# Relation products on column halves in the scores stage; PSUM-resident terms and one K/V product in the heads stage of a four-layer graph network

## The chip, the cores and the metric

One core of one Trainium2 chip runs the whole program as one launch. The metric is the device time in microseconds (us) of one execution; the time before is the median of three runs.

## What is computed

Four graph layers follow each other on 100,000 nodes with 64 features, each as `x = x + layer(relu(layernorm(x)))`. The change touches two of them. In the first (a typed graph transformer over 50,000 edges), every edge needs a logit from the query of its target and the key of its source, through one of eight 64x64 relation matrices:

```
qW = jnp.einsum('nd,rde->rne', q, rel_att)
t_edge = qW[etype, dst]
score = jnp.sum(t_edge * k[src], axis=-1)
```

In the last (four heads of 16 features), edges are grouped by target:

```
score = jnp.sum(k[src] * q[dst], axis=-1)
score = jnp.exp(jnp.clip(score / SCALE, -5.0, 5.0))
wv = jax.ops.segment_sum(v[src] * score[..., None], dst, num_segments=n)
z = jax.ops.segment_sum(score, dst, num_segments=n)
wv = wv / (z[..., None] + 1.0)
o = wv.reshape(n, OH) @ Wo + bo
h = feats @ Wf + bf + o
ln = (h - mu) * jax.lax.rsqrt(var + LN_EPS) * gamma + beta
return h + ln
```

## The kernel before

The program runs stages one after the other, each a block of its own that ends with a barrier: tables, dense, scores, softmax, attend, difference, propagate, mlp, heads. The edge stages walk over 98 groups of 512 edges (NG, GE). Each engine runs its own loop over the groups; a group passes through several turns of the loop (`st` is the newest group, `st.back(k)` the one that came in k turns ago), and semaphores order the engines among each other. Inside an engine the order is that of the code: an instruction that waits holds all that stand behind it. Buffers mostly come in threes (U).

**Scores** (line 855 on). GpSimd (POOL) issues four indirect gathers of source rows per group, and for 50 late groups four more for the target rows. VectorE (DVE) normalises the rows (L156, L160, L185, L195, L199), lays them out by node type (L993), masks the queries by relation into `qx` (L954, four times), and multiplies the relation products with the keys (L980, `prod`). TensorE (PE) per turn: 16 transposes (L1048), four transposes of `prod` (L1056), the queries (L1062), the four relation products, all accumulated into the 64 partitions of `ps_r` (L1068), and keys and values in one product `ps_kv` (L1074). Each f32 product runs as two passes, so that the four relation products are eight. ScalarE (ACT) copies `ps_kv` to SBUF (L1014: rows 0 to 63 are keys, 64 to 127 values), the transposed rows in two halves (L1008), squares (L172), sums `prod` over the features (L1027, four times an activation and the reading of its accumulator), and takes the root (L190) for which the reciprocal (L195) on DVE waits.

**Heads** (line 1862 on). POOL issues per group four indirect gathers (L1385) and four indirect scatters of result rows (L1910), in one queue. PE per turn: the output products `ps_h` (L2050, L2052: eight products, for the group of three turns ago), the transposes of the gathered rows (L2060), the head sums `ps_s` (L2065), then Q, K and V, each a product with 64 columns of weights (L2069, L2072, L2074). DVE per turn: the weighted values `wz` (L1940), the key-query product (L1945), a scan over the edges for the segment sums (L1950, `wv`), a scan that spreads the target rows (L1959, `xb`), the sum of squares (L185), the clip (L1967), the reciprocal of the norm (L195), then alternately the layernorm (L1970, L1979, L1988) and the division by the segment sum: a first reciprocal from ACT as exp(-ln(z+1)), improved by a Newton step (L1975, L1983), and its product (L1993). ACT: squares for the norm (L2006), copies and biases (L2010, L2028, L2036), logarithms and exponentials (L2013, L2017, L2021, L2024, L2032). `wz`, `rz`, `tz` and `rn` lie in SBUF; DVE's products and scans read two tensors each:

```
v.tensor_tensor(wz[i][0:D, :], vt[i][:, :], wz[i][0:D, :], ALU.mult).then_inc(wz_done, 1)
...
v.tensor_tensor_scan(wv[i][:, ::-1], same[i][:, ::-1], wz[i][:, ::-1],
                     0.0 if c.first() else wv[(i - 1) % U][:, 0:1],
                     ALU.mult, ALU.add).then_inc(wv_done, 1)
```

Of the kernel before, what the change touches and what calls it, by code (L numbers as in the profile page):

```python
# [348 lines left out]
def tables(nc, e, dst_row, chunk_id, edge_id, src_idx, dst_idx, node_type, consts, weights):  # L349
# [5 lines left out]
    with ExitStack() as ctx:  # L355
# [30 lines left out]
        with nc.Block() as block:  # L386
# [468 lines left out]
def scores(nc, e):  # L855
# [4 lines left out]
    with ExitStack() as ctx:  # L860
# [29 lines left out]
        with nc.Block() as block:  # L890
# [56 lines left out]
            def _(v):  # L947
                def body(st):
# [1231 lines left out]
```

## Time and profile before

| | |
|---|---|
| median of three runs | 5600.74 us (5594.84 to 5606.01) |
| profiled execution, its own time | 5609.01 us |
| its span in the profile | 5607.2 us |
| mean granted TensorE clock | 0.814 of full speed |
| busy share of the span | PE 77%, DVE 78%, ACT 43%, POOL 61% |

A profile shows one execution. An engine's busy time is the union of its instructions; a row of the timeline gives start and duration of an instruction (or of several of one kind that follow each other) from the span's start, and in brackets how long the engine stood idle before it and whose work ended that. The busy shares are means over nine stages with different limits, so that the stages have to be read one by one. PEld is the loading of weights, which runs beside PE. A POOL row covers the issue of a transfer, not its movement.

### The profile page before, as it was taken

How to read it: one execution, taken by the hardware profiler on the slowest of the kernel's cores; microseconds unless marked ns; L12 is line 12 of the kernel's file. 1: busy time of each engine (PE TensorE's matmuls, PEld its weight loads, DVE VectorE, ACT ScalarE, POOL GpSimd, SP SyncE). 2: the span in 40 equal slices, each digit the busy share in tenths (PEclk: the TensorE clock that was granted, in tenths of full speed). 3: DMA queues.
4: the chain of work that ended last, by engine and by line, in shares of the span. 5: the costliest groups of instructions: out<-in, count | busy, mean ns of one | idle time of the engine just before them, and what ended most of it. 6: DMA issues, size and time to landing. Idle time of an engine off the chain costs nothing. (4 is left out here: it accounts for less than half of the span.)

```text
span 5607.2 us, 71337 instructions
## 1 busy us (share of the span) xinstructions
PE 4322.4 (77%) x17616; PEld 2452.3 (44%) x17681; DVE 4400.0 (78%) x7837; ACT 2421.0 (43%) x7859; POOL 3429.4 (61%) x3159
## 2 busy tenths in 40 slices
PE   0577777699999969999766656666888777778886
PEld 0455555444444435666555532222333344344443
DVE  5788888788888879999888856666888666666665
ACT  0687878544444424555444422222333333333333
POOL 1666667576666720000277767776777577777776
PEclk9999999899999989999855555556999777777666
DMA  9433346444444429999644434554766322222221
GB/s 356 144 120 114 119 139 166 116 94 91 91 92 91 93 49 274 286 286 285 191 102 101 102 90 118 119 121 119 177 175 173 101 66 64 64 65 65 61 62 35
DMA packets 833416, 725.10 MB, mean 129 GB/s; under 512 B 535904, under 2 KB 543010, under 8 KB 832880
## 3 DMA queue, kind: packets, MB, share of 16 engines
q1 hardware_dynamic: 534000, 513.27, 31.8%
q0 software_dynamic: 101440, 90.01, 9.2%
q10 hardware_dynamic: 197568, 117.25, 6.8%
q8 instruction: 149, 2.44, 0.2%
q14 instruction: 259, 2.12, 0.1%
HBM read 450.28 MB, written 273.76 MB: 129 GB/s over the span
## 5 line engine op out<-in xcount | busy, mean ns | idle before, releaser
L1385 POOL DMA_INDIRECT df_hs<-u,keep_idx x392 | 394.5, 1006 | 821.4 <-POOLq L246 702.2
L899 POOL DMA_INDIRECT sc_xg<-t,keep_gather x392 | 439.7, 1122 | 255.2 <-issue 107.9
L805 POOL DMA_INDIRECT t<-keep_ptr_pay,keep_scat_ptr x392 | 404.5, 1032 | 300.0 <-POOLq L246 123.7
L1385 POOL DMA_INDIRECT hd_gat<-u,keep_idx x392 | 480.1, 1225 | 148.5 <-issue 112.6
L1910 POOL DMA_INDIRECT out_x<-hd_x,keep_scat_out x392 | 454.4, 1159 | 137.7 <-issue 117.4
L1385 POOL DMA_INDIRECT pr_gat<-sd,keep_idxsd x392 | 419.5, 1070 | 134.6 <-issue 119.3
L1385 POOL DMA_INDIRECT ml_gat<-u,keep_idx x392 | 399.4, 1019 | 145.1 <-issue 119.3
L1374 PE MATMUL at_ps_m<-at_vx,keep_msg_twice 128*128 128x512 f32 x784 | 361.3, 604 | 22.8 <-DVE at_vx L1265 22.8
L1068 PE MATMUL sc_ps_r<-sc_qx,keep_weights 128*64 128x512 f32 x784 | 357.5, 598 | 1.3 <-DVE sc_prod L980 1.3
L682 ACT ACTIVATE den_dh<-den_dc,den_dn_rstd 128x64 f32<-128x64 f32 x1176 | 300.9, 335 | 103.1 <-DVE den_dn_rstd L232 102.9
L2050 PE MATMUL hd_ps_h<-keep_weights,hd_xb 128*128 128x128 f32 x784 | 245.4, 413 | 127.3 <-DVE hd_wn L1993 127.3
L1265 DVE SCALAR_TENSOR_TENSOR at_vx<-at_et,keep_consts,at_v 128x512 f32<-128x512 int32 x392 | 296.5, 758 | 10.0 <-DMA at_et<-in_etype_row 10.0
L2050 PEld LDWEIGHTS hd_ps_h<-keep_weights,hd_xb 128*128 128x128 f32 x784 | 194.6, 305 | 245.3 <-DVE hd_wn L1993 206.6
L2010 ACT COPY hd_ht<-hd_ps_t 64x512 f32<-64x512 f32 x98 | 56.8, 579 | 533.9 <-PE hd_ps_t L2060 533.9
L768 PE MATMUL den_ps_dh<-keep_weights,den_dh3t 128*128 128x256 f32 x784 | 236.0, 430 | 64.4 <-DVE den_df L662 64.4
L1545 PE MATMUL df_ps_p<-keep_weights,df_prod 64*128 64x64 f32 x784 | 189.8, 421 | 119.5 <-ACT df_junk_p L1528 119.5
L1014 ACT COPY sc_kv<-sc_ps_kv 128x512 f32<-128x512 f32 x98 | 57.5, 586 | 511.4 <-PE sc_ps_kv L1074 511.4
L954 DVE SCALAR_TENSOR_TENSOR sc_qx<-sc_et,keep_consts,sc_ps_q 128x512 f32<-128x512 int32 x392 | 273.2, 737 | 6.0 <-PE sc_ps_r L1068 5.9
L223 DVE TENSOR_REDUCE den_dn_ss<-den_dn_sq 128x8 f32<-128x512 f32 x294 | 195.3, 665 | 94.6 <-ACT den_dn_sq L218 94.6
L1684 PE MATMUL pr_ps_t<-keep_consts,pr_gm 128*64 128x128 f32 x392 | 104.0, 421 | 206.8 <-DVE pr_gm L1647 205.1
L820 POOL DMA_INDIRECT den_xd<-t,keep_gather x192 | 203.7, 1061 | 91.6 <-issue 53.0
L906 POOL DMA_INDIRECT sc_xg<-t,keep_gather x200 | 216.1, 1081 | 61.0 <-issue 47.3
(311 smaller groups left out, 12237.0 us busy)
## 6 DMA issues: line engine op xcount, KB each, us to landing
u<-den_dh SPq DMA_DIRECT2D x196, 256.0 KB
t<-tab_row ACTq DMA_DIRECT2D x98, 272.0 KB, 11.2
tab_x<-in_x SPq DMA_DIRECT2D x98, 256.0 KB
den_dx<-in_x SPq DMA_DIRECT2D x98, 256.0 KB
out_x<-den_dx SPq DMA_DIRECT2D x98, 256.0 KB
sc_et<-in_etype_row SPq DMA_DIRECT2D x98, 256.0 KB
at_v<-vt SPq DMA_DIRECT2D x196, 128.0 KB
at_et<-in_etype_row SPq DMA_DIRECT2D x98, 256.0 KB
```

What stands on the lines that cost most here:

```text
L682: m = a.activation(h[b.s][:, j, :], cent[:, j, :], ACT.Relu, scale=n.rstd[:, j:j + 1])
L768: m = pe.matmul(self.ps_h[:, 2 * c:2 * c + 2, :, :], self.h3t[:, c * P:(c + 1) * P], e.W["wf2"], start=False, stop=(c % 2 == 1), skip_grou ...
L805: pool.indirect_dma_start(pairs, bass.IndirectOffsetOnAxis(ap=e.scat_ptr[:, c:c + 1], axis=0), e.ptr_pay[:, c, :], None, bounds_check=NP * ...
L899: pool.indirect_dma_start(xg[i][:, u, :], None, e.T0, bass.IndirectOffsetOnAxis(ap=e.gather0[:, b.n, u:u + 1], axis=0), bounds_check=NP - ...
L906: pool.indirect_dma_start(xg[i][:, TU + u, :], None, e.T0, bass.IndirectOffsetOnAxis(ap=e.gather0[:, b.n, TU + u:TU + u + 1], axis=0), bou ...
L954: return v.scalar_tensor_tensor(out=qx[:, r, :], in0=et[b.s][:, :], scalar=e.C["rels"][:, r:r + 1], in1=ps_q[:, :], op0=ALU.is_equal, op1= ...
L1068: m = pe.matmul(ps_r[:, :], e.W["att"][:, r * D:(r + 1) * D], qx[:, r, :], start=(r == 0), stop=(r == 3))
L1265: return v.scalar_tensor_tensor(out=vx[st.s][:, r, :], in0=et[st.s][:, :], scalar=e.C["rels"][:, r:r + 1], in1=vin[st.s][:, :], op0=ALU.is ...
L1374: m = pe.matmul(ps_m[d.s][:, :], e.msg_twice[:, r, :, :].rearrange("p a f -> p (a f)"), vx[d.s][:, r, :], start=(r == 0), stop=(r == 3))
L1385: pool.indirect_dma_start(gat[i][:, u, :], None, table, bass.IndirectOffsetOnAxis(ap=idx_all[:, c:c + 1], axis=0), bounds_check=rows - 1, ...
L1910: pool.indirect_dma_start(e.out, bass.IndirectOffsetOnAxis(ap=e.scat_out[:, c:c + 1], axis=0), x4[i][:, u, :], None, bounds_check=NP - 1, ...
L2050: pe.matmul(ps_h[i][:, u, :], xb[i][:, u * P:(u + 1) * P], e.W["wfx"], start=(u == 0), stop=False, skip_group_check=True)
```

## The change

In scores, the relation products 0 and 1 go to partitions 0 to 63 of `ps_r`, products 2 and 3 to partitions 64 to 127, issued in the order 0, 2, 1, 3; the two halves are added later by the sum over `prod`, which has 128 rows now. For it the keys are needed on both halves, so ACT copies them twice (`kk`), and the values by themselves. In heads, `wz` (the exponentials, one buffer in place of three), the first reciprocal `rz` and the Newton term `rn` lie in PSUM; K and V come from one product with 128 columns of weights; the squares are summed by ACT (four activations with accumulator) and the norm's inverse root comes from ACT's exponential, so that a reduction and a reciprocal leave DVE. `ps_h` goes from three buffers to two. Numerators and segment sums change halves.

```diff
@@ -510,6 +511,9 @@
+link(v.tensor_copy(e.wkv[:, 0:D], e.W["wk"]))
+link(v.tensor_copy(e.wkv[:, D:P], e.W["wv"]))
+link(v.tensor_copy(e.bv_up[D:P, :], e.W["bv"][0:D, :]))
@@ -868,14 +872,15 @@
-kv = [s.sb(f"kv{i}", [P, GE]) for i in range(U)]
-prod = s.sb("prod", [D, GE])
-lsum = s.sb("lsum", [P, TU, D])
+kv = [s.sb(f"v{i}", [D, GE]) for i in range(U)]
+kk = [s.sb(f"kk{i}", [P, GE]) for i in range(U)]
+prod = s.sb("prod", [P, GE])
+lsum = s.sb("lsum", [P, TU, P])
...
-ps_q, ps_kv, ps_r, ps_l = s.ps("q", [P, GE]), s.ps("kv", [P, GE]), s.ps("r", [D, GE]), s.ps("l", [P, TU, D])
+ps_q, ps_kv, ps_r, ps_l = s.ps("q", [P, GE]), s.ps("kv", [P, GE]), s.ps("r", [P, GE]), s.ps("l", [P, TU, P])
@@ -929,7 +934,7 @@
-        sp.dma_start(e.VT[:, bass.ds(b.n * GE, GE)], kv[b.s][D:P, :]).then_inc(v_out[b.s], 16)
+        sp.dma_start(e.VT[:, bass.ds(b.n * GE, GE)], kv[b.s][:, :]).then_inc(v_out[b.s], 16)
@@ -977,7 +982,7 @@
-        v.tensor_tensor(prod[:, :], ps_r[:, :], kv[g.s][0:D, :], ALU.mult).then_inc(prod_done, 1)
+        v.tensor_tensor(prod[:, :], ps_r[:, :], kk[g.s][:, :], ALU.mult).then_inc(prod_done, 1)
@@ -1011,7 +1016,9 @@
-        a.copy(kv[b.s][:, :], ps_kv[:, :]).then_inc(kv_kept, 1)
+        a.copy(kk[b.s][0:D, :], ps_kv[0:D, :])
+        a.copy(kk[b.s][D:P, :], ps_kv[0:D, :])
+        a.copy(kv[b.s][:, :], ps_kv[D:P, :]).then_inc(kv_kept, 1)
@@ -1053,7 +1060,7 @@
-            m = pe.transpose(ps_l[:, u, :], prod[:, u * P:(u + 1) * P], e.C["ident"][0:D, 0:D])
+            m = pe.transpose(ps_l[:, u, :], prod[:, u * P:(u + 1) * P], e.C["ident"])
@@ -1064,8 +1071,10 @@
-        for r in range(4):
-            m = pe.matmul(ps_r[:, :], e.W["att"][:, r * D:(r + 1) * D], qx[:, r, :], start=(r == 0), stop=(r == 3))
+        for r in (0, 2, 1, 3):
+            half = ps_r[(r // 2) * D:(r // 2) * D + D, :]
+            m = pe.matmul(half, e.W["att"][:, r * D:(r + 1) * D], qx[:, r, :], start=(r % 2 == 0), stop=(r % 2 == 1),
+                          skip_group_check=True)
@@ -1872,25 +1881,26 @@
-vt = [s.sb(f"vt{i}", [D, GE]) for i in range(U)]
+vt = [s.sb(f"vt{i}", [P, GE]) for i in range(U)]
...
-wz = [s.sb(f"wz{i}", [P, GE]) for i in range(U)]
...
-rz = s.sb("rz", [P, GE])
-tz = s.sb("tz", [P, GE])
-rn = s.sb("rn", [D, GE])
...
+tz = s.sb("tz", [D, GE])
...
-ps_t, ps_q, ps_k, ps_v, ps_s = s.ps("t", [D, GE]), s.ps("q", [D, GE]), s.ps("k", [D, GE]), s.ps("v", [D, GE]), s.ps("s", [P, GE])
-ps_h = [s.ps(f"h{i}", [P, TU, 2 * D]) for i in range(U)]
+ps_t, ps_q, ps_kv, ps_s = s.ps("t", [D, GE]), s.ps("q", [D, GE]), s.ps("kv", [P, GE]), s.ps("s", [P, GE])
+ps_k, ps_v = ps_kv[0:D, :], ps_kv[D:P, :]
+wz, inv = s.ps("wz", [P, GE]), s.ps("inv", [P, GE])
+rz, rn = inv[0:D, :], inv[D:P, :]
+H = 2
+ps_h = [s.ps(f"h{i}", [P, TU, 2 * D]) for i in range(H)]
@@ -1932,22 +1942,22 @@
-    ch = Chain(v, nrm.chain, g, 3)
+    ch = Chain(v, nrm.chain, g, 2)
...
-        v.tensor_tensor(wz[i][0:D, :], vt[i][:, :], wz[i][0:D, :], ALU.mult).then_inc(wz_done, 1)
-    if b.on():
-        v.wait_ge(k_ready, b.n + 1)
+        v.tensor_tensor(wz[D:P, :], vt[i][D:P, :], wz[D:P, :], ALU.mult).then_inc(wz_done, 1)
+    if b.on():
+        v.wait_ge(kv_ready, b.n + 1)
...
-        v.scalar_tensor_tensor(out=prod[:, :], in0=ps_k[:, :], scalar=e.W["bk"][0:D, :], in1=qt[b.s][:, :],
+        v.scalar_tensor_tensor(out=prod[:, :], in0=ps_k, scalar=e.W["bk"][0:D, :], in1=qt[b.s][:, :],
...
-        v.tensor_tensor_scan(wv[i][:, ::-1], same[i][:, ::-1], wz[i][:, ::-1],
+        v.tensor_tensor_scan(wv[i][:, ::-1], same[i][:, ::-1], wz[:, ::-1],
@@ -1959,20 +1969,19 @@
-    if g.on():
-        nrm.sumsq(v, g)
...
-        nrm.recip(v, ch, g)
-        ch.put(v.tensor_tensor(f1[:, :, :], ps_h[g.s][:, :, 0:D], nrm.over(nrm.rstd), ALU.mult))
+        v.wait_ge(nrm.rooted, g.n + 1)
+        wait(v, x4_done, g.n)
+        ch.put(v.tensor_tensor(f1[:, :, :], ps_h[g.n % H][:, :, 0:D], nrm.over(nrm.rstd), ALU.mult))
...
-        v.scalar_tensor_tensor(out=tz[D:P, :], in0=wv[i][D:P, :], scalar=1.0, in1=rz[D:P, :],
+        v.scalar_tensor_tensor(out=tz[:, :], in0=wv[i][0:D, :], scalar=1.0, in1=rz,
@@ -1980,17 +1989,17 @@
-        v.scalar_tensor_tensor(out=rn[:, :], in0=tz[D:P, :], scalar=-2.0, in1=rz[D:P, :],
+        v.scalar_tensor_tensor(out=rn, in0=tz[:, :], scalar=-2.0, in1=rz,
...
-        v.tensor_tensor(x4[g.s][:, :, :], f1[:, :, :], ps_h[g.s][:, :, D:2 * D], ALU.add).then_inc(x4_done, 1)
+        v.tensor_tensor(x4[g.s][:, :, :], f1[:, :, :], ps_h[g.n % H][:, :, D:2 * D], ALU.add).then_inc(x4_done, 1)
...
-        v.scalar_tensor_tensor(out=wn[i][0:D, :], in0=wv[i][0:D, :], scalar=-1.0, in1=rn[:, :],
+        v.scalar_tensor_tensor(out=wn[i][0:D, :], in0=wv[i][D:P, :], scalar=-1.0, in1=rn,
@@ -2002,15 +2011,16 @@
-        wait(a, nrm.summed, g.n)
-        a.activation(nrm.sq[:, :, :], ps_h[g.s][:, :, 0:D], ACT.Square).then_inc(nrm.squared, 1)
+        for u in range(TU):
+            m = a.activation(nrm.sq[:, u, :], ps_h[g.n % H][:, u, 0:D], ACT.Square, accum_out=nrm.ss[:, u:u + 1])
+        m.then_inc(nrm.summed, 1)
...
-        wait(a, v_ready, st.n)
+        wait(a, kv_ready, st.n)
@@ -2018,22 +2028,23 @@
-        a.activation(nrm.std[:, :], nrm.std[:, :], ACT.Exp, scale=0.5).then_inc(nrm.rooted, 1)
+        wait(a, nrm.chain, 2 * g.n - 1)
+        a.activation(nrm.rstd[:, :], nrm.std[:, :], ACT.Exp, scale=-0.5).then_inc(nrm.rooted, 1)
...
-        wait(a, wv_done, b.n - (U - 1))
-        a.activation(wz[b.s][:, :], clip[:, :], ACT.Exp).then_inc(w_done, 1)
-    if st.on():
-        a.wait_ge(v_ready, st.n + 1)
+        wait(a, wv_done, b.n)
+        a.activation(wz[:, :], clip[:, :], ACT.Exp).then_inc(w_done, 1)
+    if st.on():
+        a.wait_ge(kv_ready, st.n + 1)
...
-        a.activation(vt[st.s][:, :], ps_v[:, :], ACT.Identity, bias=e.W["bv"][0:D, :]).then_inc(v_kept, 1)
+        a.activation(vt[st.s][D:P, :], ps_v, ACT.Identity, bias=e.bv_up[D:P, :]).then_inc(v_kept, 1)
@@ -2045,11 +2056,11 @@
-        wait(pe, x4_done, f.n - (U - 1), e.pe_passed)
+        wait(pe, x4_done, f.n - (H - 1), e.pe_passed)
...
-            pe.matmul(ps_h[i][:, u, :], xb[i][:, u * P:(u + 1) * P], e.W["wfx"], start=(u == 0),
+            pe.matmul(ps_h[f.n % H][:, u, :], xb[i][:, u * P:(u + 1) * P], e.W["wfx"], start=(u == 0),
...
-            m = pe.matmul(ps_h[i][:, u, :], wn[i][:, u * P:(u + 1) * P], e.W["wob"], start=False,
+            m = pe.matmul(ps_h[f.n % H][:, u, :], wn[i][:, u * P:(u + 1) * P], e.W["wob"], start=False,
@@ -2069,9 +2080,8 @@
-        pe.matmul(ps_k[:, :], e.W["wk"][0:D, :], ht[:, :], start=True, stop=True).then_inc(k_ready, 1)
...
-        pe.matmul(ps_v[:, :], e.W["wv"][0:D, :], ht[:, :], start=True, stop=True).then_inc(v_ready, 1)
+        pe.matmul(ps_kv[:, :], e.wkv[0:D, :], ht[:, :], start=True, stop=True).then_inc(kv_ready, 1)
```

## Rows read from the trace of the kernel before

**Rows 1.** Windows of dense, scores, heads: length, busy us, clock

```profile
core 0: us, PE busy (x) PEld busy (x) DVE busy (x) ACT busy (x) POOL busy (x), PEclk, DMA share, GB/s
180.00:1060.00 880.00, 676.30 (x3813) 507.74 (x3878) 772.80 (x1535) 707.13 (x2127) 596.65 (x573) 0.95 0.43 130
1087.40:2021.80 934.40, 915.89 (x3433) 431.41 (x3434) 822.75 (x1347) 396.38 (x1322) 650.83 (x587) 0.99 0.42 91
4402.00:5590.00 1188.00, 933.08 (x2744) 485.32 (x2744) 796.16 (x1277) 445.23 (x883) 930.41 (x780) 0.70 0.23 62
```

**Rows 2.** Groups by line, heads, POOL: busy us, mean ns, idle before

```profile
L1385 POOL DMA_INDIRECT hd_gat<-u,keep_idx x392 | 480.1, 1225 | 148.5 <-issue 112.6 <-POOLq L246 29.2 <-DVE hd_x L1988 6.4
L1910 POOL DMA_INDIRECT out_x<-hd_x,keep_scat_out x392 | 454.4, 1159 | 137.7 <-issue 117.4 <-DVE hd_x L1988 19.5 <-PE hd_ps_t L2060 0.9
```

**Rows 3.** Scatters of heads by tile: ns minimum/median/maximum

```profile
L1910 POOL DMA_INDIRECT out_x<-hd_x,keep_scat_out x392: 966/994/2108, 4452.7 to 5594.4; - x196
```

**Rows 4.** Timeline, heads, POOL: start us, us, instruction, idle before

```profile
5014.95 2.10 POOL L1910 DMA_INDIRECT out_x<-hd_x,keep_scat_out  x1 [0.30 <-issue]
...
5018.67 0.97 POOL L1910 DMA_INDIRECT out_x<-hd_x,keep_scat_out  x1 [0.30 <-issue]
```

**Rows 5.** Timeline of heads, DVE, one turn

```profile
5014.96 1.27 DVE L1950 TENSOR_TENSOR_SCAN hd_wv<-hd_same,hd_wv,hd_wz 128x512 f32<-128x512 f32 x1
5018.78 1.28 DVE L1959 TENSOR_TENSOR_SCAN hd_xb<-hd_same,hd_xb,hd_xl 128x512 f32<-128x512 f32 x1 [2.55 <-PE hd_ps_h L2052]
...
5022.02 0.18 DVE L195 RECIPROCAL hd_hd_n_rstd<-hd_hd_n_std 128x4 f32<-128x4 f32 x1 [0.31 <-ACT hd_hd_n_std L2024]
5022.23 0.42 DVE L1970 TENSOR_TENSOR hd_f<-hd_ps_h,hd_hd_n_rstd 128x256 f32<-128x256 f32 x1
...
5023.41 0.43 DVE L1979 TENSOR_TENSOR hd_f<-hd_f,keep_weights 128x256 f32<-128x256 f32 x1
...
5024.98 0.68 DVE L1993 SCALAR_TENSOR_TENSOR hd_wn<-hd_wv,hd_rn 64x512 f32<-64x512 f32 x1
```

**Rows 6.** Timeline of heads, PE, the first output product of three turns

```profile
5014.80 0.79 PE L2050 MATMUL hd_ps_h<-keep_weights,hd_xb 128*128 128x128 f32 x2
...
5025.72 0.49 PE L2050 MATMUL hd_ps_h<-keep_weights,hd_xb 128*128 128x128 f32 x2 [2.02 <-DVE hd_wn L1993]
...
5034.93 0.80 PE L2050 MATMUL hd_ps_h<-keep_weights,hd_xb 128*128 128x128 f32 x2 [2.47 <-DVE hd_wn L1993]
```

**Rows 7.** Timeline of scores, PE, one turn

```profile
1408.85 1.95 PE L1062 MATMUL sc_ps_q<-sc_ht,keep_weights 128*128 128x512 f32 x4
1410.73 3.65 PE L1068 MATMUL sc_ps_r<-sc_qx,keep_weights 128*64 128x512 f32 x8
1414.31 1.98 PE L1074 MATMUL sc_ps_kv<-sc_ht,keep_weights 128*128 128x512 f32 x4
```

**Rows 8.** Timeline of scores, DVE

```profile
1406.04 0.68 DVE L160 SCALAR_TENSOR_TENSOR sc_sc_n_cent<-sc_sc_n_sum,sc_xg 128x512 f32<-128x512 f32 x1
1406.65 2.06 DVE L954 SCALAR_TENSOR_TENSOR sc_qx<-sc_et,keep_consts,sc_ps_q 128x512 f32<-128x512 int32 x3
...
1411.26 0.20 DVE L195 RECIPROCAL sc_sc_n_rstd<-sc_sc_n_std 128x8 f32<-128x8 f32 x1 [0.79 <-ACT sc_sc_n_std L190]
...
1416.39 2.05 DVE L954 SCALAR_TENSOR_TENSOR sc_qx<-sc_et,keep_consts,sc_ps_q 128x512 f32<-128x512 int32 x3
```

**Rows 9.** Timeline of scores, ACT

```profile
1406.79 0.59 ACT L1014 COPY sc_kv<-sc_ps_kv 128x512 f32<-128x512 f32 x1 [5.26 <-PE sc_ps_kv L1074]
1407.66 1.01 ACT L1008 COPY sc_ht<-sc_ps_t 128x1024 f32<-128x1024 f32 x1 [0.29 <-PE sc_ps_t L1048]
```

**Rows 10.** Timeline of scores, POOL

```profile
1406.21 1.38 POOL L899 DMA_INDIRECT sc_xg<-t,keep_gather  x1 [0.30 <-issue]
1407.90 1.00 POOL L899 DMA_INDIRECT sc_xg<-t,keep_gather  x1 [0.31 <-issue]
```

**Rows 11.** Timeline of dense, PE, two products on the two row halves

```profile
709.78 1.13 PE L757 MATMUL den_ps_dhid<-den_dh2t,keep_weights 64*128 64x512 f32 x4 [0.24 <-ACT den_dh2t L696]
```

More of the change, by code:

```diff
@@ L317, in build @@
         e.bq8 = keep.sb("bq8", [P, 1])
+        e.wkv, e.bv_up = keep.sb("wkv", [P, P]), keep.sb("bv_up", [P, 1])
         e.bfo = keep.sb("bfo", [P, D])
@@ L1874, in heads @@
         qt = [s.sb(f"qt{i}", [D, GE]) for i in range(U)]
-        vt = [s.sb(f"vt{i}", [D, GE]) for i in range(U)]
+        vt = [s.sb(f"vt{i}", [P, GE]) for i in range(U)]
         prod = s.sb("prod", [D, GE])
         clip = s.sb("clip", [P, GE])
-        wz = [s.sb(f"wz{i}", [P, GE]) for i in range(U)]
         wv = [s.sb(f"wv{i}", [P, GE]) for i in range(U)]
-        lnz = s.sb("lnz", [P, GE])
-        rz = s.sb("rz", [P, GE])
-        tz = s.sb("tz", [P, GE])
-        rn = s.sb("rn", [D, GE])
+        lnz = s.sb("lnz", [D, GE])
+        tz = s.sb("tz", [D, GE])
         wn = [s.sb(f"wn{i}", [P, GE]) for i in range(U)]
@@ L1886, in heads @@
         x4 = [s.sb(f"x4{i}", [P, TU, D]) for i in range(U)]
-        ps_t, ps_q, ps_k, ps_v, ps_s = s.ps("t", [D, GE]), s.ps("q", [D, GE]), s.ps("k", [D, GE]), s.ps("v", [D, GE]), s.ps("s", [P, GE])
-        ps_h = [s.ps(f"h{i}", [P, TU, 2 * D]) for i in range(U)]
+        ps_t, ps_q, ps_kv, ps_s = s.ps("t", [D, GE]), s.ps("q", [D, GE]), s.ps("kv", [P, GE]), s.ps("s", [P, GE])
[4 more added lines that the diff above has]
+        ps_h = [s.ps(f"h{i}", [P, TU, 2 * D]) for i in range(H)]
         nrm = s.norm("n", TU)
         gathered, xl_in, same_in, x4_out = [s.sems(n) for n in ("g", "xl", "sa", "xo")]
-        (turned, ht_kept, xb_done, k_ready, q_ready, v_ready, q_kept, v_kept, prod_done, s_ready, clip_done,
+        (turned, ht_kept, xb_done, kv_ready, q_ready, q_kept, v_kept, prod_done, s_ready, clip_done,
          w_done, wz_done, wv_done, lnz_done, rz_done, tz_done, rn_done, wn_done, h_ready, x4_done, lnc, ones_in) = [
-            s.sem(n) for n in ("tu", "htk", "xb", "kr", "qr", "vr", "qk", "vk", "pd", "sr", "cl", "wd",
+            s.sem(n) for n in ("tu", "htk", "xb", "kvr", "qr", "qk", "vk", "pd", "sr", "cl", "wd",
                                "wzd", "wvd", "lz", "rz", "tz", "rn", "wn", "hr", "x4", "ln", "on")]
@@ L2012, in body @@
                         a.wait_ge(wv_done, c.n + 1)
-                        a.activation(lnz[D:P, :], wv[c.s][D:P, :], ACT.Ln, bias=e.C["ones"][D:P, 0:1]).then_inc(lnz_done, 1)
+                        a.activation(lnz[:, :], wv[c.s][0:D, :], ACT.Ln, bias=e.C["ones"][0:D, 0:1]).then_inc(lnz_done, 1)
                     if g.on():
@@ L2020, in body @@
                         wait(a, rn_done, c.n)
-                        a.activation(rz[D:P, :], lnz[D:P, :], ACT.Exp, scale=-1.0).then_inc(rz_done, 1)
+                        a.activation(rz, lnz[:, :], ACT.Exp, scale=-1.0).then_inc(rz_done, 1)
                     if g.on():
                         a.wait_ge(lnc, g.n + 1)
-                        a.activation(nrm.std[:, :], nrm.std[:, :], ACT.Exp, scale=0.5).then_inc(nrm.rooted, 1)
+                        wait(a, nrm.chain, 2 * g.n - 1)
+                        a.activation(nrm.rstd[:, :], nrm.std[:, :], ACT.Exp, scale=-0.5).then_inc(nrm.rooted, 1)
                     if st.on():
```

## The prediction

> **What bounds the kernel now.** The page's busy shares are means over nine stages, so I read the windows first, for the two stages that change [rows 1]. Scores: 934.4 us from the first row sum to the last, 97 turns, 9.63 us a turn; TensorE is busy 915.89 us of it at a granted clock of 0.99, DVE 822.75, POOL 650.83. Heads: 1188 us, of which POOL is busy 930.41, PE 933.08 at a mean clock of 0.70.
>
> For heads the groups by line come next, POOL's alone [rows 2]. Its 784 issues hold it for 480.1 + 454.4 = 934.5 us; of the 286.2 us between them 112.6 + 117.4 = 230.0 are put down to issue, 0.29 us each, which no engine can shorten, 29.2 is the stage's start, and only 6.4 + 19.5 + 0.9 are waits for others. So POOL is never idle by the fault of another engine: its sum, 1220.7 us, is the stage. What is not fixed is the length of an issue. The median scatter takes 994 ns, the mean 1159, the longest 2108 [rows 2, 3]. The timeline shows why [rows 4, 5]: the scatter issued at 5014.95, 0.01 us before DVE's scan L1950 (5014.96 to 5016.23), lasts until 5017.05, 0.82 us beyond the scan; the one at 5018.67, issued 0.11 us before the next scan, takes 0.97. An issue that starts under such a DVE instruction waits for its end. Scores tells which instructions do this [rows 8, 10]: the gather at 1406.21, under L160 (two SBUF tensors), takes 1.38 us; the one at 1407.90, under a mask L954 (one tensor in SBUF, one in PSUM), takes 1.00. Two SBUF inputs block; one does not.
>
> For scores I followed the waits: the reciprocal stands 0.79 us waiting for ACT's root [rows 8], ACT's first copy of a turn 5.26 us for the key product [rows 9], and PE hardly waits. That is a ring through three engines. DVE's masks end at 1406.65 + 2.06 = 1408.71; queries, relation products, keys and values follow on PE until 1414.31 + 1.98 = 1416.29, 7.58 us [rows 7, 8]. From ACT's copy of them (1406.79, one turn earlier) through its other work to the reciprocal (1411.26) are 4.47 us; from the reciprocal to the end of the next masks (1416.39 + 2.05 = 1418.44) 7.18 [rows 8, 9]. The ring of 19.23 us spans two turns: 9.62 a turn, against 9.63 measured. PE's own sum, 915.89/97 = 9.44, lies just under it.
>
> **The change, heads.** wz, rz and rn go to PSUM. Per turn the DVE instructions with two SBUF tensors are the scans L1950 and L1959 (1.27, 1.28), L1979 (0.43), and the four products of 64x512 elements L1940, L1975, L1983, L1993, each counted at the 0.68 of L1993 [rows 5]: 5.70 us. After the change only L1959 and L1979 have two: 1.71 us, 30%. Of POOL's busy time 784 x 0.994 = 779 us is undisturbed, so 155 us are delay. If delay goes with the blocking time, 30% or 46 us stay and 109 go. The ends are 0 and all 155. POOL's sum per turn, (934.5 + 230.0)/98 = 11.88, becomes 10.77.
>
> What is late next is the loop of DVE and PE. One turn, from output product to output product, took 5025.72 - 5014.80 = 10.92 us where the first pair of passes lasts 0.79 us, at the lower clock level (1.2 GHz), and 9.21 in the next, where it lasts 0.49, at the upper (2.4) [rows 6]. The removed reciprocal and its hand-over take about 0.2 off both. The reduction before it lies in a wait for PE, but its going frees DVE. So 10.7 and 9.0: the first is level with POOL's 10.77. At a mean clock of 0.70, 40% of the time is at the upper level [rows 1], and the mean of the loop, 10.0, leaves room; I take off 0.1 us a turn, 9 us, for the turns where it does not. Heads: -100 us.
>
> The rest of heads is costed at nothing. K and V in one product take passes off PE, cover POOL's queue, and the joint result comes when K came. Four squares with accumulator for one square make ACT perhaps 0.5 us longer a turn; it is busy 445.23 of 1188 us and does them first, on products of the turn before [rows 1]; uncovered they would cost 49 us. A single wz adds no wait: the exponential waits for the clip, which follows the scan of the previous group in DVE's order; two ps_h do not either, since the division that releases the product stands behind the result of two groups before. DVE from PSUM is no slower: L1970 reads it in 0.42 us, L1979 reads SBUF in 0.43 [rows 5]. Writing PSUM from DVE shows nowhere; between nothing and 0.1 us for each of its two writers I take nothing, as reading costs none. The three copies in the first stage run once; at 0.68 each they are 2 us at most.
>
> **The change, scores.** Eight passes of relation products start over 1414.31 - 1410.73 = 3.58 us, 0.45 each [rows 7]. If the column halves run side by side they take four slots, 1.79: -1.79. Column halves show nowhere in the trace; row halves do: two products of the same size, four passes, done in 1.13 us [rows 11] where the four of the queries take 1.95 [rows 7]. Ends: nothing saved, and 1.79; I take 1.79, by that row. On ACT two more copies of 0.59 stand ahead of everything, less the 0.29 it now waits behind the first: +0.89; summing 128 columns where there were 64 costs (1.01 - 0.59)/512 x 64 = 0.05, four times, +0.2 [rows 9]. The ring changes by -1.79 + 1.09 = -0.70, 0.35 a turn, 34 us; with overlap between copies up to 0.5 a turn. I take 0.4, 40 us. The doubled height of `prod` costs DVE nothing, as it works on partitions in parallel; its transposes are as many.
>
> **Sum.** 5609.0 (the profiled execution's own time, span 5607.2) - 100 - 40 = 5469. The median of the runs shown is 8.3 us below that execution, so the forecast is **5461 us**.
>
> **Where the skill speaks against it.** In the row of 5014.95 an indirect scatter waited for a scan with two SBUF inputs, and the sum goes by that. The Trainium skill (SBUF — State Buffer, "Who interferes with whom") has such an instruction contend only with a GpSimd instruction that reads SBUF, and infers that issuing descriptors needs the write side, so that a tensor_tensor would not stall it. By that reading the scans would not be the cause and heads would gain nothing (second rival); the rows speak for the read, as the offsets of an indirect transfer lie in SBUF.
>
> **The rivals.**
> First: the column halves run one after the other. The ring then grows by 1.09 us, 0.55 a turn, +53: 5469 - 8.3 + 40 + 53 = about 5554. For it: no row shows two column halves at once. Against: rows 11.
> Second: POOL's issues stay as long as they are, because the delay comes from something else that DVE does at these moments. Heads 0, scores -40: 5561. Against it are the two gathers of scores under different instructions [rows 8, 10].
> Third, on the slower side: the clock in scores. Relieved of 1.79 us a turn, PE pauses in each; if the granted clock falls as in heads (0.70 there, with gaps of 2 us in front of the output product [rows 1, 6]), its 9.44 - 1.79 = 7.65 us become 15.3 at 1.2 GHz. With 60% of the turns there, the mean is 0.6 x 15.3 + 0.4 x 9.2 = 12.9 us, +3.2 a turn, +316; with heads -100 the time is 5817. It decides from (140)/(98 x 6.1), about a quarter of the turns. Against it: dense holds 0.95 with PE busy 676.30 of 880 us, 77% [rows 1]; scores would be at 83%.
> That the DVE loop of heads binds at the lower clock throughout (10.9 a turn) is no case of its own: it costs some 10 us more.
>
> **How the numbers follow.** Forecast 0.66, first rival 0.14, second 0.13, third 0.04; 0.03 for heads and scores both failing, near no change. The forecast's own range is 5405 (155 gone in heads, 0.5 a turn in scores, no loss to the loop: 5601 - 155 - 49 = 5397, cut a little) to 5500 (60 in heads, 40 in scores). With both first rivals the range is 5405 to 5565. A measurement of this kernel tells about 0.2%, 11 us, from no change. Faster 0.91, same 0.04, slower 0.05.
>
> **What would show it.** In heads: mean issue of gathers and scatters near 1.05 us, those under L1950's successor near 0.99 and those under L1959's still up to 2; POOL's waits for DVE below 40 us; the first output product every 10.9 us. In scores: the eight passes within 1.9 us, 9.2 us between row sums, the root's wait on DVE still there, ACT's copies starting earlier, clock 0.99. Passes that still start 0.45 us apart prove the first rival; issue lengths as before the second; a clock under 0.9 in scores the third.

## The result, and the profile after

The changed kernel takes 5478.19 us (median of 8 runs, 5475.39 to 5484.02) against 5602.15 for the kernel before on the same chip: a ratio of 0.9781, interval 0.977 to 0.9791, 124 us less. The forecast was 5461. In the profiles the span falls from 5607.2 to 5482.2 us, by 125.0 (the profiled execution after took 5483.96 us). From the first start to the last end on a stage's tiles, heads shrinks from 1192.1 to 1101.4 us (-90.7) and scores from 973.5 to 944.8 (-28.7). The other 5.6 us lie almost all in propagate, which the change does not touch: from its first row sum to its last are 518.9 us here, 524.9 before, and 514.4 to 523.2 in the ten experiments, in no order that goes with their edits.

The windows of the changed kernel, scores and then heads (length, busy us of PE, PEld, DVE, ACT, POOL with counts, granted clock, DMA share, GB/s):

```profile
1089.90:2000.00 910.10, 773.07 (x3436) 389.71 (x3436) 823.93 (x1347) 526.87 (x1513) 662.12 (x587) 0.99 0.43 93
4370.00:5465.00 1095.00, 852.79 (x2548) 452.60 (x2548) 730.52 (x1079) 480.44 (x1569) 837.87 (x780) 0.65 0.25 68
```

In scores PE gave up 143 us of work and the stage only 24 between its first and last row sum, 934.4 to 910.1 [rows 1]: 9.63 to 9.38 us a turn. PE is now busy for 85% of that window, and its granted clock stayed at 0.99. In heads the clock fell a little, 0.70 to 0.65, and the stage became faster.

Heads, groups by line, POOL of the changed kernel (busy us, mean ns, idle before):

```profile
L1920 POOL DMA_INDIRECT out_x<-hd_x,keep_scat_out x392 | 438.1, 1118 | 139.1 <-issue 118.0 <-DVE hd_x L1997 20.8 <-PE hd_ps_t L2071 0.3
L1394 POOL DMA_INDIRECT hd_gat<-u,keep_idx x392 | 404.5, 1032 | 149.4 <-issue 113.5 <-POOLq L246 30.2 <-DVE hd_x L1997 5.2
```

POOL's busy time went from 934.5 [rows 2] to 842.6 us, by 91.9; its idle time hardly moved (286.2 to 288.5). That is the stage's gain. The gathers lost nearly all their delay (1225 to 1032 ns), the scatters little (1159 to 1118). The timeline shows which delay stayed. POOL, then DVE, in one turn:

```profile
5002.38 1.01 POOL L1920 DMA_INDIRECT out_x<-hd_x,keep_scat_out  x1 [0.31 <-issue]
...
5004.99 1.45 POOL L1920 DMA_INDIRECT out_x<-hd_x,keep_scat_out  x1 [0.30 <-issue]
```

```profile
5002.02 1.26 DVE L1960 TENSOR_TENSOR_SCAN hd_wv<-hd_same,hd_wv,hd_ps_wz 128x512 f32<-128x512 f32 x1
5004.38 1.28 DVE L1969 TENSOR_TENSOR_SCAN hd_xb<-hd_same,hd_xb,hd_xl 128x512 f32<-128x512 f32 x1 [1.10 <-PE hd_ps_h L2063]
```

Two scans of the same length: under the one whose second input now lies in PSUM the scatter takes 1.01 us; under the one that still reads two SBUF tensors it takes 1.45 and ends 0.78 us after the scan, where it was 0.82 in [rows 4, 5]. Counted over the stage by the DVE instruction under which an issue starts, the 96 that start under the first scan last 1.02 us on average, the 95 under the second 1.55. Before, 84 started under that second scan and lasted 1.34. Against the undisturbed 0.99 us that is a delay of 53 us where it was 29: of the removed delay a part came back here.

Scores, timeline of the changed kernel, PE (eight passes of relation products in the second line), DVE and ACT:

```profile
1402.99 1.96 PE L1069 MATMUL sc_ps_q<-sc_ht,keep_weights 128*128 128x512 f32 x4 [1.51 <-DVE sc_qx L959]
...
1404.88 1.94 PE L1076 MATMUL sc_ps_r<-sc_qx,keep_weights 128*64 128x512 f32 x8
...
1406.74 1.98 PE L1083 MATMUL sc_ps_kv<-sc_ht,keep_weights 128*128 128x512 f32 x4
```

```profile
1400.79 2.06 DVE L959 SCALAR_TENSOR_TENSOR sc_qx<-sc_et,keep_consts,sc_ps_q 128x512 f32<-128x512 int32 x3
...
1404.71 0.20 DVE L195 RECIPROCAL sc_sc_n_rstd<-sc_sc_n_std 128x8 f32<-128x8 f32 x1 [0.40 <-ACT sc_sc_n_std L190]
...
1409.81 2.06 DVE L959 SCALAR_TENSOR_TENSOR sc_qx<-sc_et,keep_consts,sc_ps_q 128x512 f32<-128x512 int32 x3
...
1414.37 0.20 DVE L195 RECIPROCAL sc_sc_n_rstd<-sc_sc_n_std 128x8 f32<-128x8 f32 x1 [1.03 <-ACT sc_sc_n_std L190]
```

```profile
1408.77 0.58 ACT L1019 COPY sc_kk<-sc_ps_kv 64x512 f32<-64x512 f32 x1 [4.08 <-PE sc_ps_kv L1083]
...
1409.36 0.58 ACT L1020 COPY sc_kk<-sc_ps_kv 64x512 f32<-64x512 f32 x1
...
1409.95 0.59 ACT L1021 COPY sc_v<-sc_ps_kv 64x512 f32<-64x512 f32 x1
...
1410.56 1.01 ACT L1013 COPY sc_ht<-sc_ps_t 128x1024 f32<-128x1024 f32 x1
```

The eight passes start over 1406.74 - 1404.88 = 1.86 us where they took 3.58 [rows 7]: the column halves run side by side. One by one, they start in pairs 7 ns apart, and a pair every 0.42 to 0.47 us. Read as in the prediction, the ring is now: end of masks to end of keys and values, 1406.74 + 1.98 - 1402.85 = 5.87 (7.58 before); from ACT's first copy to the reciprocal, 1414.37 - 1408.77 = 5.60 (4.47); from a reciprocal to the end of the next masks, 1411.87 - 1404.71 = 7.16 (7.18). Together 18.63 us over two turns, 9.31 a turn, against 9.38 measured. The three copies start 0.59 us apart, so nothing of them overlaps.

### The profile page after: what moved, and what is told of

Its sections match the earlier page's. It is cut to its first block and busy times, and to the rows that moved or that the text cites. A ratio compares the mean times of both kernels' runs of the same rounds, so it can differ in the third digit from the quotient of the medians.

```text
span 5482.2 us, 71734 instructions
## 1 busy us (share of the span) xinstructions
PE 4100.8 (75%) x17420; PEld 2379.5 (43%) x17485; DVE 4332.8 (79%) x7644; ACT 2592.8 (47%) x8741; POOL 3341.4 (61%) x3159
## 5 line engine op out<-in xcount | busy, mean ns | idle before, releaser
L809 POOL DMA_INDIRECT t<-keep_ptr_pay,keep_scat_ptr x392 | 404.6, 1032 | 299.8 <-POOLq L246 125.2
L904 POOL DMA_INDIRECT sc_xg<-t,keep_gather x392 | 439.6, 1122 | 223.0 <-issue 103.4
L1920 POOL DMA_INDIRECT out_x<-hd_x,keep_scat_out x392 | 438.1, 1118 | 139.1 <-issue 118.0
L1394 POOL DMA_INDIRECT hd_gat<-u,keep_idx x392 | 404.5, 1032 | 149.4 <-issue 113.5
L1069 PE MATMUL sc_ps_q<-sc_ht,keep_weights 128*128 128x512 f32 x392 | 196.0, 623 | 120.3 <-DVE sc_qx L959 109.4
L911 POOL DMA_INDIRECT sc_xg<-t,keep_gather x200 | 227.5, 1137 | 61.0 <-issue 46.1
L1554 PEld LDWEIGHTS df_ps_p<-keep_weights,df_prod 64*128 64x128 f32 x784 | 174.2, 325 | 161.1 <-DVE df_prod L1465 159.2
```

The lines of the kernel that those rows point to most:

```text
L809: pool.indirect_dma_start(pairs, bass.IndirectOffsetOnAxis(ap=e.scat_ptr[:, c:c + 1], axis=0), e.ptr_pay[:, c, :], None, bounds_check=NP * ...
L904: pool.indirect_dma_start(xg[i][:, u, :], None, e.T0, bass.IndirectOffsetOnAxis(ap=e.gather0[:, b.n, u:u + 1], axis=0), bounds_check=NP - ...
L911: pool.indirect_dma_start(xg[i][:, TU + u, :], None, e.T0, bass.IndirectOffsetOnAxis(ap=e.gather0[:, b.n, TU + u:TU + u + 1], axis=0), bou ...
L1394: pool.indirect_dma_start(gat[i][:, u, :], None, table, bass.IndirectOffsetOnAxis(ap=idx_all[:, c:c + 1], axis=0), bounds_check=rows - 1, ...
L1554: m = pe.matmul(ps_p[:, u, :], prod[b.s][:, u * P:(u + 1) * P], e.W["proj"][0:D, :], start=(u == 0), stop=(u == TU - 1), skip_group_check= ...
L1920: pool.indirect_dma_start(e.out, bass.IndirectOffsetOnAxis(ap=e.scat_out[:, c:c + 1], axis=0), x4[i][:, u, :], None, bounds_check=NP - 1, ...
```

## The experiments

Ratios are against the kernel before on the same chip: 5596.76 us for the first four runs below, 5604.46 for the run with only the reciprocal and the Newton term in SBUF and for the run with both gains together, 5601.6 for the other four. The changed kernel was not run again beside them, so that differences against it are against its 5478.19 us; as the kernel before differs by up to 8 us between these sets, such a difference is uncertain by about as much. Each diff is against the changed kernel.

**One stage at a time.** The first run keeps heads of the change and puts scores back as it was, the second the reverse.

```diff
-for r in (0, 2, 1, 3):
-    half = ps_r[(r // 2) * D:(r // 2) * D + D, :]
...
+for r in range(4):
+    m = pe.matmul(ps_r[:, :], e.W["att"][:, r * D:(r + 1) * D], qx[:, r, :], start=(r == 0), stop=(r == 3))
```

> The heads part of the change alone, scores as before. If the two parts are independent: about 93 us below the kernel before (ratio 0.983 to 0.985), POOL's mean issue in heads 1.03 and 1.12 us as in the changed kernel. If the scores part gave heads something (a different phase of POOL), less than 80.

Measured: 5503.96 us, ratio 0.983 (0.9814 to 0.9847), 93 us less than before.

```diff
-wz, inv = s.ps("wz", [P, GE]), s.ps("inv", [P, GE])
...
+wz = [s.sb(f"wz{i}", [P, GE]) for i in range(U)]
+rz = s.sb("rz", [P, GE])
```

> The scores part alone, heads as before. If the parts are independent: 25 to 30 us below the kernel before (ratio about 0.995), 9.38 us from row sum to row sum. POOL's issues in heads as before (means 1.22 and 1.16 us).

Measured: 5569.57 us, 0.9947 (0.9931 to 0.9964), 27 us less; POOL in heads takes 479.6 and 450.1 us, as before. 93 + 27 = 120 of the 124 us: the two stages gain independently, and heads has three quarters of it.

**Everything of heads except PSUM.** The new order, the joint product, ACT's sums, the single `wz` and the two `ps_h` stay; only the two buffers go to SBUF.

```diff
-wz, inv = s.ps("wz", [P, GE]), s.ps("inv", [P, GE])
+wz, inv = s.sb("wz", [P, GE]), s.sb("inv", [P, GE])
```

> The changed kernel with wz, rz and rn in SBUF again; one K/V product, sums of squares on ACT, no reciprocal on DVE and two ps_h stay. If two SBUF inputs of DVE delay POOL's issues and that was the gain of heads: 80 to 100 us slower than the changed kernel, about 5570, issue means back at 1.16 to 1.22 us. If the relief of DVE and PE made the gain: within 20 us of the changed kernel.

Measured: 5568.28 us, 0.9947 (0.993 to 0.9964). That is the time of the kernel with the old heads. Groups by line, heads, POOL of this run:

```profile
L1394 POOL DMA_INDIRECT hd_gat<-u,keep_idx x392 | 501.9, 1280 | 149.3 <-issue 112.9 <-POOLq L246 30.0 <-DVE hd_x L1997 6.4
L1920 POOL DMA_INDIRECT out_x<-hd_x,keep_scat_out x392 | 440.0, 1122 | 133.4 <-issue 117.3 <-DVE hd_x L1997 14.8 <-PE hd_ps_t L2071 1.3
```

941.9 us of issues: the whole gain of heads hangs on where the two buffers lie, and all its other edits together are worth nothing that can be measured by themselves, in either direction. Two of them make the room: before and after, heads has eight PSUM tiles of 2 KB a partition, and K and V in one tile and two `ps_h` for three free the two that `wz` and the reciprocal take.

**Only `wz` in SBUF.** Its product and its scan, 0.68 + 1.27 = 1.95 us a turn, read two SBUF tensors again.

```diff
-wz, inv = s.ps("wz", [P, GE]), s.ps("inv", [P, GE])
+wz, inv = s.sb("wz", [P, GE]), s.ps("inv", [P, GE])
```

> The changed kernel with only wz in SBUF again (one buffer), so that the product L1940 and the scan L1950 of the kernel before have two SBUF inputs again. By the blocking theory 1.95 of the 3.99 us of freed blocking time come back: 40 to 55 us slower than the changed kernel, and issues that start under the wv scan last 1.5 us again. By the rival (relief of DVE and PE): no difference.

Measured: 5553.82 us, 0.9928 (0.9908 to 0.9948), about 76 us more than the changed kernel, well above what was expected. POOL's groups of this run, then its timeline and DVE's:

```profile
L1394 POOL DMA_INDIRECT hd_gat<-u,keep_idx x392 | 486.0, 1240 | 148.8 <-issue 110.7 <-POOLq L246 29.6 <-DVE hd_x L1997 8.5
L1920 POOL DMA_INDIRECT out_x<-hd_x,keep_scat_out x392 | 433.9, 1107 | 136.0 <-issue 117.0 <-DVE hd_x L1997 17.5 <-PE hd_ps_t L2071 1.5
```

```profile
5010.15 2.35 POOL L1920 DMA_INDIRECT out_x<-hd_x,keep_scat_out  x1 [0.30 <-issue]
```

```profile
5009.74 0.74 DVE L1955 SCALAR_TENSOR_TENSOR hd_prod<-hd_ps_kv,keep_weights,hd_qt 64x512 f32<-64x512 f32 x1
5010.41 1.27 DVE L1960 TENSOR_TENSOR_SCAN hd_wv<-hd_same,hd_wv,hd_wz 128x512 f32<-128x512 f32 x1
```

The issues take 919.9 us, 77 more. An issue that begins 0.26 us ahead of the scan, under the key-query product L1955 with its one input in SBUF, is held through all of the scan: 2.35 us, again 0.82 beyond the scan's end. This is the dearest case of the run: 62 issues start under L1955 and last 2.22 us on average, 76 us more than undisturbed ones, and 47 start under the scan itself, 31 us more. In the changed kernel 45 start under L1955 and last 1.00.

**Only the reciprocal and the Newton term in SBUF.** This is the counterpart: three products of 0.68 us, 2.04 us a turn.

```diff
-wz, inv = s.ps("wz", [P, GE]), s.ps("inv", [P, GE])
+wz, inv = s.ps("wz", [P, GE]), s.sb("inv", [P, GE])
```

> Only the first reciprocal and the Newton term go back to SBUF; wz stays in PSUM. Three products of 64x512 on DVE (tz, rn, wn) then read two SBUF tensors again, 3 x 0.68 = 2.0 us a turn, as much as wz alone gave back (its product and the scan, 1.95 us), which cost 76 us over the changed kernel. Theory A, the delay of POOL's issues goes with the time in which DVE reads two SBUF tensors: +60 to +80 us over the changed kernel (about 5545), POOL busy 900 us or more. Theory B, what counts is where in POOL's rhythm a blocking instruction lies and how long a single one is (a product of 0.68 us delays one issue by less than a scan of 1.27, and the delay taken by one spares the next): as wz and these three together cost 90, these alone cost 90 - 76 = 14 to 40 us (5492 to 5518), POOL busy 855 to 880 us.

Measured: 5496.48 us, 0.9811 (0.9795 to 0.9827), 18 us more than the changed kernel. POOL's groups:

```profile
L1920 POOL DMA_INDIRECT out_x<-hd_x,keep_scat_out x392 | 443.1, 1130 | 137.9 <-issue 118.0 <-DVE hd_x L1997 19.6 <-PE hd_ps_t L2071 0.3
L1394 POOL DMA_INDIRECT hd_gat<-u,keep_idx x392 | 415.5, 1060 | 148.8 <-issue 110.1 <-POOLq L246 29.6 <-DVE hd_x L1997 8.9
```

858.6 us of issues, 16 more. The same blocking time costs 77 us of issues when most of it is one scan, and 16 when it is three short products. Theory A, delay in proportion to the time, falls.

**The remaining scan too.** ACT copies the mask `same` into PSUM, and the scan L1969 reads it there; for its bank the transposed rows and the queries share one.

```diff
-v.tensor_tensor_scan(xb[j][:, ::-1], same[j][:, ::-1], xl[j][:, ::-1],
+v.wait_ge(same_kept, st.n + 1)
+v.tensor_tensor_scan(xb[j][:, ::-1], ps_same[:, ::-1], xl[j][:, ::-1],
...
+a.copy(ps_same[:, :], same[st.s][:, :]).then_inc(same_kept, 1)
```

> The changed kernel with a copy of `same` in PSUM (by ACT, 0.59 us a turn; ps_t and ps_q share a bank) for the scan xb, so that this scan has one SBUF input. By the blocking theory the last big delay goes: issues that start under it take 0.98 us instead of 1.55, POOL's busy time in heads falls by about 50 us. POOL's turn would be 10.3 us; if the loop of DVE and PE then holds at the lower clock (10.7 us a turn there), 15 to 30 us faster than the changed kernel and POOL waits for DVE for the first time; if it doesn't, 45 to 55 us faster.

Measured: 5426.77 us, 0.969 (0.9674 to 0.9706), 51 us less than the changed kernel. POOL's groups:

```profile
L1395 POOL DMA_INDIRECT hd_gat<-u,keep_idx x392 | 400.5, 1022 | 149.2 <-issue 110.1 <-POOLq L246 30.0 <-DVE hd_x L2001 9.2
L1923 POOL DMA_INDIRECT out_x<-hd_x,keep_scat_out x392 | 387.1, 987 | 141.8 <-issue 118.3 <-DVE hd_x L2001 23.6
```

787.6 us of issues, 55 less, and only 9 above the 779 of undisturbed ones. POOL's waits for DVE and PE, 32.8 us, are 6 more than in the changed kernel, and its pauses above 0.7 us lie in the first 50 and the last 35 us of the stage: the loop of DVE and PE does not bind even here.

**The column halves undone.** All four relation products go to the lower half again; `prod` has 64 rows and its sums 64 columns, while ACT still makes all three copies, one of which nobody reads.

```diff
-for r in (0, 2, 1, 3):
-    half = ps_r[(r // 2) * D:(r // 2) * D + D, :]
...
+for r in range(4):
+    m = pe.matmul(ps_r[0:D, :], e.W["att"][:, r * D:(r + 1) * D], qx[:, r, :], start=(r == 0), stop=(r == 3))
```

> The changed kernel with all four relation products accumulated in the lower half again, one after the other, and `prod` of 64 rows; ACT's two extra copies stay. If the ring masks - relation products - keys - ACT - reciprocal sets the turn of scores: legs 7.58 + 5.4 + 7.17 us over two turns, 10.1 us a turn against 9.4, so 60 to 75 us slower than the changed kernel and 40 to 50 us over the scores part undone. If PE's sum set it: 9.5 us a turn, about 15 us slower than the changed kernel.

Measured: 5577.02 us, 0.996 (0.9946 to 0.9974), 99 us more than the changed kernel, more than expected. Lines of DVE, then the timeline of PE and ACT in this run:

```profile
L156 DVE TENSOR_REDUCE sc_sc_n_sum<-sc_xg x98: 670/676/687, 1082.0 to 2084.7; 128x8 f32<-128x512 f32 x98
```

```profile
1405.05 1.98 PE L1069 MATMUL sc_ps_q<-sc_ht,keep_weights 128*128 128x512 f32 x4 [0.75 <-ACT sc_ht L1013]
1406.96 3.65 PE L1075 MATMUL sc_ps_r<-sc_qx,keep_weights 128*64 128x512 f32 x8
1410.54 1.98 PE L1081 MATMUL sc_ps_kv<-sc_ht,keep_weights 128*128 128x512 f32 x4
...
1415.42 1.98 PE L1069 MATMUL sc_ps_q<-sc_ht,keep_weights 128*128 128x512 f32 x4 [0.76 <-ACT sc_ht L1013]
```

```profile
1402.20 0.58 ACT L1019 COPY sc_kk<-sc_ps_kv 64x512 f32<-64x512 f32 x1 [5.02 <-PE sc_ps_kv L1081]
1403.99 1.01 ACT L1013 COPY sc_ht<-sc_ps_t 128x1024 f32<-128x1024 f32 x1
```

A turn is 1002.7/97 = 10.34 us, where the two-turn ring, 18.63 + 1.72 for the passes - 0.2 for the shorter sums, would give 10.08. Another ring has taken over, and it closes within one turn: ACT's three copies (1402.20 to 1403.99, 1.79 us), the copy of the transposed rows and its hand-over to PE (to 1405.05, 1.06), then queries, relation products, keys and values on PE until 1410.54 + 1.98 = 1412.52 (7.47), and 0.05 to the next copy: 10.37. PE waits in it for ACT, not for the masks. In the changed kernel the same path is 8.6 us long and does not bind; the extra copies are affordable because the passes became shorter.

**The order of the four products.** 0, 1, 2, 3 in place of 0, 2, 1, 3, so that two products of one half follow each other.

```diff
-for r in (0, 2, 1, 3):
+for r in (0, 1, 2, 3):
```

> The changed kernel with the relation products issued in the order 0, 1, 2, 3, each pair of one half together. If products are issued in order, only 1 and 2 can run side by side: the eight passes take about 2.7 us instead of 1.9, the ring grows by 0.8 over two turns, 30 to 40 us slower. If the halves queue on their own, no difference.

Measured: 5485.3 us, 0.979 (0.9774 to 0.9807), against 0.9781 (0.977 to 0.9791) no difference that can be measured. PE's timeline:

```profile
1410.93 1.94 PE L1076 MATMUL sc_ps_r<-sc_qx,keep_weights 128*64 128x512 f32 x8
1412.80 1.98 PE L1083 MATMUL sc_ps_kv<-sc_ht,keep_weights 128*128 128x512 f32 x4
```

The eight passes again start over 1.87 us, in pairs 13 ns apart. The theory that passes start strictly in order, so that neighbours on one half would cost the overlap, falls.

**ACT's three copies behind the root.** They move, with their waits, from the head of ACT's turn to behind the sums over `prod` and the root.

```diff
-if b.on():
-    a.wait_ge(kv_ready, b.n + 1)
...
+if b.on():
+    a.wait_ge(kv_ready, b.n + 1)
...
+    a.copy(kk[b.s][0:D, :], ps_kv[0:D, :])
+    a.copy(kk[b.s][D:P, :], ps_kv[0:D, :])
+    a.copy(kv[b.s][:, :], ps_kv[D:P, :]).then_inc(kv_kept, 1)
```

> The changed kernel with ACT's three copies of keys and values moved behind the root, off the ring; the same work. By the ring theory the first copy of transposed rows starts 1 us or more earlier; the ring gives 8.8 us a turn, DVE with its shortest wait for the root 8.9 to 9.0, so 30 to 45 us faster than the changed kernel. If DVE alone is the bound of scores by now: no gain.

Measured: 5438.47 us, 0.9705 (0.9689 to 0.9721), 40 us less than the changed kernel, as the theory of the ring had it. Row sums and DVE's reciprocal in this run:

```profile
L156 DVE TENSOR_REDUCE sc_sc_n_sum<-sc_xg x98: 673/679/687, 1084.5 to 1952.1; 128x8 f32<-128x512 f32 x98
```

```profile
L195 DVE RECIPROCAL sc_sc_n_rstd<-sc_sc_n_std 128x8 f32<-128x8 f32 x96 | 19.4, 202 | 23.9 <-ACT sc_sc_n_std L190 20.8
```

867.6/97 = 8.94 us a turn; the reciprocal's wait for the root, 64.5 us in the same window of the changed kernel, is 20.8. DVE, busy 822.51 of the 867 us, is now the nearest bound of the stage.

**Both gains together**, the late copies and the copy of `same`.

> The two edits that each gained, together: ACT's three copies behind the root in scores (-40 us by itself) and the copy of same in PSUM in heads (-51 us by itself). They lie in different stages with a barrier between, so the theory that each shortens its own stage alone expects the sum, 5478 - 40 - 51 = 5387 us, ratio 0.961 to 0.963, with scores at 8.95 us a turn and POOL's issues in heads at 0.99 and 1.02 us. The rival that one stage's gain is given back in another (a clock that falls after less rest, a stage that starts later by its loads) expects 5400 or more.

Measured: 5376.14 us (5374.4 to 5385.96), 0.9603 (0.9587 to 0.9619): 102 us less than the changed kernel, where the sum of the two was 91. Row sums, then POOL's groups:

```profile
L156 DVE TENSOR_REDUCE sc_sc_n_sum<-sc_xg x98: 672/679/686, 1082.1 to 1948.2; 128x8 f32<-128x512 f32 x98
```

```profile
L1395 POOL DMA_INDIRECT hd_gat<-u,keep_idx x392 | 400.9, 1023 | 150.6 <-issue 109.4 <-POOLq L246 31.4 <-DVE hd_x L2001 9.8
L1923 POOL DMA_INDIRECT out_x<-hd_x,keep_scat_out x392 | 386.3, 986 | 139.8 <-issue 120.1 <-DVE hd_x L2001 19.4 <-PE hd_ps_tq L2078 0.3
```

Both stages are as in the single runs (8.93 us a turn, 787.2 us of issues), so nothing is given back. From first start to last end, scores is 899.9 and heads 1046.8 us long, together 99.5 us less than in the profile of the changed kernel; of its other stages dense is 4.7 and tables 3.2 us shorter, which none of the edits touch.

## Why the prediction was right, and where it was off

**What bounds heads, and by what.** Right, and shown: POOL's sum is the stage (-91.9 us busy, -90.7 us long), and an issue is held by a DVE instruction that reads two SBUF tensors. `wz` in SBUF, the reciprocal in SBUF, both there, and `same` out of it moved POOL's issues by 77, 16, 99 and -55 us and the kernel by 76, 18, 90 and -51. The second rival, that the delay comes from something else, is out. The rule that the prediction weighed against the change also has its answer: the scatter of 1.45 us under the scan from SBUF and that of 1.01 under the scan from PSUM decide it. The Trainium skill (SBUF — State Buffer, "Who interferes with whom") says that DVE with two SBUF inputs contends with a GpSimd instruction that reads SBUF, and the runs agree; its inference that issuing descriptors is not stalled by such an instruction does not hold for these indirect transfers.

**The size of it.** The step that failed is "If delay goes with the blocking time, 30% or 46 us stay and 109 go": 842.6 - 779 = 63 stayed and 92 went. The pair of runs with one buffer each shows why: blocking time has no single price. If an issue were held only by an instruction under which it starts, a longer one would meet more issues and hold each for longer, and its delay would grow with the square of its length. By squares of the durations [rows 5], scaled to the 155 us of before (1.27² + 1.28² + 4 x 0.68² + 0.43² = 5.29), 1.82 remain after the change, an estimated 53 us; `wz` in SBUF gives 3.90 or 114, the reciprocal in SBUF 3.21 or 94, no scan from SBUF 0.18 or 5. Measured were 63, 141, 79 and 8; by proportion to the time it would be 47, 100, 102 and 12. The squares have the order right, and are nearer in each, but not exact.

The traces show two things that they leave out. First, "An issue that starts under such a DVE instruction waits for its end" is too narrow: the scan L1950 (L1960 after the change) follows DVE's instruction before it without a pause and also holds issues that begin ahead of it. With `wz` in SBUF 48 that begin 0.13 to 0.53 us ahead last to its end and beyond; before the change, too, 27 began under the product ahead of it and lasted 2.12 us on average. The scan L1969, before which DVE stood idle in 86 of 98 turns of the changed kernel, holds one that begins ahead. Whether the pause makes that difference no run tested. Second, how POOL's rhythm of 1.3 us an issue falls against DVE's: the scan L1969 now meets 95 issues in 98 turns where it met 84, more of them near its start, so that its delay grew by 24 us, more than the 17 by which 92 falls short of 109. This is read from the trace, and no run varied the phase alone.

**The loss to the loop of DVE and PE**, 9 us, did not occur: POOL's waits for DVE and PE are 26.3 us by the groups, and were 26.8, with every pause above 0.5 us in the first 50 or the last 35 us of the stage. Nor did it when POOL's turn became shorter still. The first output product of three turns on PE, in the changed kernel's timeline, with the wait between them:

```profile
5000.88 0.79 PE L2061 MATMUL hd_ps_h<-keep_weights,hd_xb 128*128 128x128 f32 x2
...
5009.73 0.49 PE L2061 MATMUL hd_ps_h<-keep_weights,hd_xb 128*128 128x128 f32 x2 [1.90 <-DVE hd_wn L2002]
...
5015.91 1.06 PE L2071 MATMUL hd_ps_t<-keep_consts,hd_gat 128*64 128x128 f32 x4 [2.91 <-DMA hd_gat<-u,keep_idx]
...
5022.80 0.79 PE L2061 MATMUL hd_ps_h<-keep_weights,hd_xb 128*128 128x128 f32 x2
```

They are 8.85 and 13.07 us apart, 10.96 on average, and the long turn waits 2.91 us for gathered rows: the pace is POOL's, (842.6 + 231.5)/98 = 10.96 a turn, where 10.77 plus 0.1 was forecast. The gain too large by 17 and the loss that did not come, 9, made -100 of -91.

**The rest of heads at nothing**: shown by the run with everything but PSUM. DVE writes PSUM at nearly the price of SBUF: medians of 702 and 689 ns for the two writers, where they took 677 and 687 into SBUF.

**Scores.** That the ring through PE, ACT and DVE sets the turn is shown by the legs read again (9.31 us of 9.38) and by the copies taken out of it (-40 us). The passes doubled (+99 us) show that PE's sum alone does not set it, as that would have cost 15; what they cost beyond the 60 to 75 of this ring belongs to the ring within one turn. Column halves side by side, taken from the row halves of [rows 11], were right: -1.72 us for -1.79. ACT's leg grew by 1.13 for 1.09. So the ring shrank by 0.60 where the working said 0.70; but the term of the sum was not 0.35 a turn, it was the 0.4 chosen for an overlap of the copies that does not exist, 40 us. Measured: 0.25 a turn, 24 us between the row sums and 29 in the stage. This term and heads, 11.3 and 9.3 us too large, less the 6.0 us by which propagate was shorter, are 14.6 of the 17.2 us between forecast and median; the profiled execution lies 5.8 us above its median, where the forecast took off 8.3.

**The rivals.** The first, halves in series, is excluded by the 1.86 us; with it the kernel would have been near 5577, not 5554, because the one-turn ring that the price overlooked takes over. The third, a falling clock in scores, is excluded by the 0.99 at 85% busy. The three copies of the first stage are no more visible than its own spread: the first row sum of scores comes at 1089.9 us (1087.4 before, 1082.0 to 1089.3 in the experiments).

## What to carry to other kernels

Where indirect transfers set the pace, look for VectorE instructions that read two SBUF tensors while they are issued, and put one input of the longest of them into PSUM first: here one long scan, directly behind another instruction, cost more than three short products of the same total. A second engine that has time can pay for it with a copy. Work that is shortened on one engine and paid for on another counts only along the ring that closes the turn: place the added copies behind the instruction for which the ring waits, and check for the next ring, which may close within a single turn.

## What was not expected

The contention also goes the other way. In scores the small copy of pointers on DVE, minimum, median and maximum in ns:

```profile
L988 DVE COPY keep_ptrs<-sc_xg x98: 154/353/370, 1092.6 to 2005.0; 128x8 f32<-128x8 f32 x98
```

Before, its median was 154 ns. POOL's issue and DVE's copy at one place:

```profile
1403.35 1.00 POOL L911 DMA_INDIRECT sc_xg<-t,keep_gather  x1 [0.31 <-issue]
```

```profile
1403.96 0.36 DVE L988 COPY keep_ptrs<-sc_xg 128x8 f32<-128x8 f32 x1
```

The copy begins 0.61 us into the issue and ends 0.03 before the issue does. So do 81 of the 98 copies of the changed kernel, begun 0.60 to 0.69 us into an issue, and 2 of 98 before; the others keep 0.15 to 0.2 us. The Trainium skill (SBUF — State Buffer, "Who interferes with whom") says that of DVE in a two-port copy and GpSimd the one that comes first has the shared pair and the other waits for it; the 81 copies agree, if they are such copies. No row shows in which mode a copy runs. It should cost nothing here, as the reciprocal behind it waits for ACT's root in any case; no run tried it by itself.

That the passes on the two column halves start side by side in both orders that were tried was not expected either: 1.87 us for eight in the one order, 1.86 in the other.
